# First layer's experts on rows sorted by expert, instead of every expert on every token

**Profile.** The page is one execution under the profiler, slowest core; times in us unless marked ns, Lnnn a source line. Parts: engine busy times, 40 slices in busy tenths (PEclk is TensorE's granted clock), DMA queues, the critical chain, the costliest instruction groups (busy, mean ns, idle before and its releaser), DMA issues. The chain is left out here.

```text
span 2166.2 us, 47592 instructions
## 1 busy us (share of the span) xinstructions
PE 1965.8 (91%) x18343; PEld 1368.9 (63%) x18343; DVE 1393.9 (64%) x3646; ACT 1115.4 (51%) x2760; POOL 659.2 (30%) x742
## 2 busy tenths in 40 slices
PE   5889999887899996998679988779999999999998
PEld 3656666576766764545465545557777777777665
DVE  4858888444555554566268862148888877777677
ACT  6847777422444543122244445257767767676222
POOL 4059600111100001017562261833333333333000
PEclk9779999899899997999875578979999999999999
DMA  1180210210100001502430013430000000000000
GB/s 51 40 40 2 28 14 2 60 19 13 58 1 1 1 1 48 172 12 40 67 130 2 23 59 94 36 106 1 2 1 2 1 1 2 1 2 1 6 15 20
DMA packets 114751, 63.69 MB, mean 29 GB/s; under 512 B 62392, under 2 KB 110048, under 8 KB 113376
## 3 DMA queue, kind: packets, MB, share of 16 engines
q1 hardware_dynamic: 102544, 51.85, 10.2%
q0 software_dynamic: 11264, 8.66, 2.9%
q10 hardware_dynamic: 720, 0.14, 0.0%
HBM read 36.76 MB, written 23.86 MB: 28 GB/s over the span
## 5 line engine op out<-in xcount | busy, mean ns | idle before, releaser
L3159 ACT ACTIVATE l_prob<-l_ps,l_neg_max 128x128 f32<-128x128 f32 (+1 forms) x512 | 208.2, 418 | 0.4 <-DVE l_neg_max L3255 0.4
L1749 DVE TENSOR_REDUCE l0a_peak<-l0a_ps 128x2 f32<-128x512 f32 x256 | 167.7, 687 | 59.2 <-PE l0a_ps L1616 57.4
L3022 POOL TENSOR_TENSOR l_prob<-l_prob,l_total 128x256 f32<-128x256 f32 x128 | 78.4, 612 | 358.5 <-DVE l_total L3261 358.5
L1706 ACT ACTIVATE l0a_prob<-l0a_pst 128x512 f32<-128x512 f32 x256 | 139.0, 596 | 81.8 <-PE l0a_pst L1621 81.1
L1616 PE MATMUL l0a_ps<-l0a_qk 32*128 32x256 f32 x1024 | 153.3, 415 | 5.9 <-DVE l0a_peak L1749 4.5
L689 ACT ACTIVATE l0e_hidden<-l0e_ph,l0f_b 128x512 f32<-128x512 f32 x128 | 87.8, 687 | 129.2 <-PE l0e_ph L600 129.2
L1621 PE MATMUL l0a_pst<-l0a_qk 32*128 32x256 f32 x1024 | 148.6, 406 | 0.2 <-ACT l0a_prob L1706 0.2
L3267 DVE COPY l_prob_t<-l_pt 128x768 f32<-128x768 f32 x128 | 122.5, 957 | 32.7 <-PE l_pt L3089 32.7
L610 PEld LDWEIGHTS l0e_py<-l0f_w,l0e_hidden 128*128 128x128 f32 x1024 | 119.7, 192 | 35.0 <-ACT l0e_hidden L689 32.6
L3023 POOL TENSOR_TENSOR l_prob<-l_prob,l_total 128x512 f32<-128x512 f32 x128 | 133.0, 1039 | 0.0
L610 PE MATMUL l0e_py<-l0f_w,l0e_hidden 128*128 128x128 f32 x1024 | 129.8, 280 | 0.3 <-ACT l0e_hidden L689 0.3
(11 more groups left out here) (545 smaller groups left out, 4887.6 us busy)
## 6 DMA issues: line engine op xcount, KB each, us to landing
l_band<-zero SPq DMA_DIRECT2D x16, 272.0 KB, 7.1
x_tok<-in_x_dram SPq DMA_DIRECT2D x2, 2048.0 KB, 8.0
l2f_w<-in_L_ffn_w_dram SPq DMA_DIRECT2D x2, 2048.0 KB, 10.0
l_rows<-l_band SPq DMA_DIRECT2D x16, 256.0 KB, 2.8
l1f_w<-in_L_ffn_W_dram SPq DMA_DIRECT2D x3, 1024.0 KB, 10.7
gd_tri<-gp_tri SPq DMA_DIRECT2D x8, 256.0 KB, 2.0
l0f_w<-gd_tri SPq DMA_DIRECT2D x8, 256.0 KB, 11.6
gd_tri<-l0f_w SPq DMA_DIRECT2D x8, 256.0 KB, 8.2
```

Of the source, the lines that this page charges most:

```text
L1706: act.activation(prob[:, (n // 2) % 2, 2 * (n % 2) + j, :, :].rearrange("p t s -> p (t s)"), pst[(2 * n + j) % 3][:, :, :].rearrange("p t ...
L1749: dve.tensor_reduce(to, ps[(2 * m + j) % 3][:, :, :], AX.X, ALU.max, negate=True).then_inc(max_ready, 1)
L3159: act.activation(prob[:, m % 4, h, cols], ps[m % 2][:, h, cols], ACT.Exp, bias=neg_max[:, m % 4, h, t:t + 1], accum_out=total[:, m % 4, h, ...
```

**Starting point.**

| what | value |
|---|---|
| time, median of three runs | 2152.17 us |
| the profiled execution (its span) | 2166.2 us |
| PE busy | 1965.8 us (91%) |
| DVE busy | 1393.9 us (64%) |
| ACT busy | 1115.4 us (51%) |
| POOL busy | 659.2 us (30%) |
| window of the recurrence, 425 to 538 us | 113.00 us |
| window of the experts, 581 to 840 us | 259.00 us |
| window of the last norms, 840 to 862 us | 22.00 us |

**Computes.**

```python
def _moe(x, gW, gb, W1, b1, W2, b2):
    ...
    gates = jax.nn.softmax(xf @ gW + gb, axis=-1)
    top2_scores, top2_idx = jax.lax.top_k(gates, 2)
    w = (jax.nn.one_hot(top2_idx, NUM_EXPERTS, dtype=xf.dtype) * top2_scores[..., None]).sum(1)
    h = jax.nn.relu(jnp.einsum('nd,edf->enf', xf, W1) + b1[:, None, :])
    y = jnp.einsum('enf,efd->end', h, W2) + b2[:, None, :]
    out = jnp.einsum('ne,end->nd', w, y)
    return out.reshape(B, T, d)
```

**Change tried.** The choice of experts moves into the recurrence: ln1 and the router run ahead of it, and VectorE ranks the experts and counts tokens there. Each token's row is written twice, by indirect transfers that GpSimd issues, to a list in memory that is sorted by expert and filled up to whole tiles of 128 rows. The list has two sets of 39 tiles (one for each half of the tokens), cleared ahead by 24 transfers. The experts then run on 39 pairs of tiles, whichever expert a tile belongs to: VectorE reads the number of the expert into a register and copies its weights and biases into a ring. Outputs go to a second list, and 64 indirect transfers gather them back. TensorE adds input and the two weighted outputs of each token with diagonal matrices. The closing norm's scale and shift move from VectorE to GpSimd.

```diff
+                nothing = c.zero[:, :, :].rearrange("p a b -> p (a b)")
+                part = TopTwo.TILES * D // TopTwo.CLEARS
+                empty = sent.rearrange("(p r) d -> p (r d)", p=P)
+                for n in range(TopTwo.CLEARS):
+                    sp.dma_start(empty[:, n * part:(n + 1) * part], nothing[:, 0:part]).then_inc(cleared, 16)
...
+class TopTwo:
+    E = 8
+    SETS = 2
+    BLOCKS = BLK // SETS
+    TILE = P
+    MOST = (2 * BLOCKS * P + E * (TILE - 1)) // TILE
+    TILES = SETS * MOST
+    CLEARS = 24
+    EARLY = 52
...
+                        if t == 1:
+                            pe.wait_ge(lane_ready, 1)
+                            chosen = r.lane.rearrange("p s e b -> p (s e b)")
+                            pe.matmul(pu[:, 0:2, :].rearrange("p g x -> p (g x)"), c.triu[:, :], chosen, start=True, stop=True)
+                            pe.matmul(pu[:, 2:4, :].rearrange("p g x -> p (g x)"), c.ones[:, :], chosen, start=True, stop=True)\
+                              .then_inc(places_ready, 1)
+                        else:
+                            keep_busy(pe, c, pu[:, 0, :], 10)
...
+                act.wait_ge(shifted, 1)
+                act.activation(r.prob, r.prob, ACT.Exp).then_inc(prob_ready, 1)
...
+                def shift():
+                    all_of = [P, BLK, E]
+                    link(dve.tensor_tensor(r.prob, r.logits, gate_b[:, :].unsqueeze(1).to_broadcast(all_of), ALU.add))
+                    link(dve.tensor_reduce(r.small, r.prob, AX.X, ALU.max))
+                    dve.tensor_tensor(r.prob, r.prob, r.small.unsqueeze(2).to_broadcast(all_of), ALU.subtract).then_inc(shifted, 1)
...
+                def compare():
+                    all_of = [P, BLK, E]
+                    dve.wait_ge(prob_ready, 1)
+                    link(dve.tensor_reduce(r.small, r.prob, AX.X, ALU.add))
+                    link(dve.reciprocal(r.small, r.small))
+                    link(dve.tensor_tensor(r.prob, r.prob, r.small.unsqueeze(2).to_broadcast(all_of), ALU.mult))
+                    for e in range(E):
+                        mine = r.prob[:, :, e:e + 1]
+                        if e + 1 < E:
+                            dve.tensor_tensor(r.beats[:, :, e + 1:, e], mine.to_broadcast([P, BLK, E - e - 1]), r.prob[:, :, e + 1:], ALU.is_ge)\
+                               .then_inc(ranked, 1)
...
+                def rank():
+                    dve.wait_ge(ranked, 2 + 2 * (E - 1))
+                    link(dve.tensor_reduce(r.rank, r.beats, AX.X, ALU.add))
+                    by_set = r.rank.rearrange("p (s b) e -> p s e b", s=r.SETS)
+                    dve.tensor_scalar(r.lane, by_set, 1.5, None, ALU.is_lt).then_inc(lane_ready, 1)
+                    link(dve.tensor_scalar(r.first, by_set, 0.5, None, ALU.is_lt))
...
+                def count():
+                    dve.wait_ge(places_ready, 1)
+                    earlier, here = (pu[:, 2 * n:2 * n + 2, :].rearrange("p g x -> p (g x)") for n in range(2))
+                    link(dve.tensor_tensor_scan(flat(r.seen), flat(r.fresh), here, 0.0, ALU.mult, ALU.add))
+                    link(dve.tensor_tensor(flat(r.place), flat(r.seen), here, ALU.subtract))
+                    dve.tensor_tensor(flat(r.place), flat(r.place), earlier, ALU.add).then_inc(places_read, 1)
...
+                shift()
                 save_scores(0, 0)
                 save_scores(0, 2)
+                compare()
                 for t in range(CH):
                     if t + 1 < CH:
                         save_scores(t + 1, 0)
                     if t > 0:
                         measure(t - 1)
                     take(t)
+                    if t == 0:
+                        rank()
                     if t + 1 < CH:
                         save_scores(t + 1, 2)
+                    if t == 1:
+                        count()
                     if t > 0:
                         scale(t - 1)
+                    if t == 1:
+                        settle()
+                    if t == 2:
+                        weigh()
                 measure(CH - 1)
                 scale(CH - 1)
                     pool.tensor_tensor(by_head(v_rest[:, t % 3, :, :]), by_head(v_tok[:, t % 2, :, :]),
                                        m.v_keep[:, t, :, :].unsqueeze(3).to_broadcast(wide), ALU.mult).then_inc(in_ready, 1)
+                def send(n):
+                    b, k = n // 2, n % 2
+                    pool.indirect_dma_start(r.sent[:, :], bass.IndirectOffsetOnAxis(r.slot[:, k, b:b + 1], 0), st.xn[:, b, :], None)\
+                        .then_inc(sent_sems[b // r.BLOCKS], 16)
                 prepare(0)
                 prepare(1)
-                for t in range(2, CH):
+                for t in range(2, 4):
                     prepare(t)
+                pool.wait_ge(ranked, 2 + 2 * (E - 1))
+                pool.wait_ge(lane_ready, 1)
+                pool.iota(r.begin[0:1, :], pattern=[[r.TILE, r.MOST]], base=0, channel_multiplier=0, allow_small_or_imprecise_dtypes=True)\
+                    .then_inc(begin_set, 1)
+                pool.wait_ge(slot_ready, 2)
+                done = 0
+                for t in range(4, CH + 1):
+                    more = 8 if t < CH else r.EARLY - done
+                    for n in range(done, done + more):
+                        send(n)
+                    done += more
+                    if t < CH:
+                        prepare(t)
...
+            r.scratch(st)
+            layer_norm(nc, c, "l0n1", st.g, st.xn, st.xnt, router=(gw, r.logits, "p b e -> p b e"),
+                       ready=((gates_fetched, 16 * len(gates)),), columns=columns)
...
+def sent_experts(nc, c, st, mem, r, w12, columns, closing, ready, sent_sems, x_in, x_fetched, fetch, fetched, blank, norm1, returned, spent):
+    PAIRS = r.TILES // 2
+    RING = 4
+    F = 2
+    FIRST = (r.MOST + 1) // 2
...
+            def by_act(i, j):
+                return j == 0 or i % 2 == 0
...
+                def load(i):
+                    if i == 0:
+                        sp.wait_ge(sent_sems[0], 32 * r.BLOCKS)
+                    if i == r.MOST // 2:
+                        sp.wait_ge(sent_sems[1], 32 * r.BLOCKS)
+                    if i >= RING:
+                        sp.wait_ge(turned, i - RING + 1)
+                    sp.dma_start(rows[:, i % RING, :, :], tiles_of(r.sent, i)).then_inc(loaded[i % RING], 16)
+                def store(i):
+                    sp.wait_ge(y_saved, i + 1)
+                    sp.dma_start(tiles_of(r.made, i), y[:, i % RING, :, :]).then_inc(stored[i % RING], 16)
+                for i in range(RING):
+                    load(i)
+                sp.dma_start(st.x[:, :, :], x_in).then_inc(x_fetched, 16)
+                for n in range(2):
+                    sp.dma_start(norms[:, n, :], closing[n]).then_inc(x_fetched, 16)
+                sp.wait_ge(blanked, len(blank))
+                for to, what in fetch:
+                    sp.dma_start(to, what).then_inc(fetched, 16)
+                for i in range(PAIRS + 3):
+                    if i + RING < PAIRS:
+                        load(i + RING)
+                    if i >= 3:
+                        store(i - 3)
...
+                def up(i):
+                    pe.wait_ge(xt_saved, i + 1)
+                    pe.wait_ge(w_copied, i + 1)
+                    if i >= 2:
+                        pe.wait_ge(relu_act, act_relus(i - 1))
+                        pe.wait_ge(relu_dve, dve_relus(i - 1))
+                    for j in range(2):
+                        for f in range(F):
+                            ins = pe.matmul(ph[2 * (i % 2) + j][:, f, :], w[:, i % RING, j, 0, f * P:(f + 1) * P], xt[:, i % 3, j * P:(j + 1) * P],
+                                            start=True, stop=True)
+                        ins.then_inc(up_ready, 1)
+                def down(i):
+                    pe.wait_ge(relu_act, act_relus(i + 1))
+                    pe.wait_ge(relu_dve, dve_relus(i + 1))
+                    if i >= 2:
+                        pe.wait_ge(y_saved, i - 1)
+                    for j in range(2):
+                        for f in range(F):
+                            ins = pe.matmul(py[i % 2][:, j, :], hidden[:, i % 2, j, f, :], w[:, i % RING, j, 1, f * P:(f + 1) * P],
+                                            start=(f == 0), stop=(f == F - 1))
+                    ins.then_inc(y_ready, 1)
+                def add_up(g):
+                    if g < 4:
+                        pe.wait_ge(relu_act, act_relus(PAIRS))
+                        pe.wait_ge(relu_dve, dve_relus(PAIRS))
+                    else:
+                        pe.wait_ge(normed, g - 3)
+                    pe.wait_ge(diag_ready, g + 1)
+                    pe.wait_ge(returned[g], 32 * GB)
+                    for j in range(GB):
+                        b, to = g * GB + j, ph[g % 4][:, j, :]
```

(224 more changed lines are left out.)

147 lines of the change are left out of this document (123 added, 24 removed).

**Outcome.** New time over old: 0.994, so faster.

The changed kernel takes 2138.23 us (median of five runs, 2133.61 to 2138.59) against 2150.93 us before: 0.994 of it, 95% interval 0.9924 to 0.9956. It is faster, by 12.7 us, where 2116 us was forecast, 36 us less than the 2152.17 us known then, with 2080 to 2160 us as the range.

The account below looks back on a forecast made before the run. VectorE was to bound the pairs, GpSimd the closing: a new stage of about 221 us, 54 us less than about 275 us, with 15 us paid back in the recurrence and 3 us for clearing and clocks, gave 2116 us, range 2080 to 2160 us.

Parts of the forecast that it names:

- The experts' old part is bound by TensorE, and 78 tiles in place of 256 shorten it; a pair costs VectorE 3.2 us, 133 us with the start: Experts: TensorE fills the old 259 us; VectorE then needs 3.2 us a pair, 125 us for 39 pairs, 8 us to start.
- TensorE's share: Pairs of tiles: about ten matmuls or transposes of 128 columns, some 2.4 us a pair, less than VectorE needs.
- The recurrence pays back 15 us, and 3 us go to clearing and to colder clocks: Recurrence: VectorE's choice work, some 20 us, delays products, 15 us on the path; clearing the list and colder TensorE clocks, 3 us.
- GpSimd then sets the pace: the closing takes 85 us and 3 us for the last store: Behind the pairs: 32 gathers at 1.0 us among norm work on GpSimd make 85 us, plus 3 us for the store.
- five groups at 12 us: Closing: GpSimd's gathers, norm work and scale and shift take about 12 us a group for five groups.
- a drained end of 20 to 25 us: Closing: a drained pipe after the five groups, 20 to 25 us within the 85 us.
- The scale and shift on GpSimd: Closing: scale and shift run on GpSimd with gathers and norm work, within about 12 us a group.
- Register reads and waits make a pair 4.6 us, and the gathers' tail is 100 us: Pairs and closing: strongest way to slower, pairs at 4.6 us and a 100 us tail give 2185 us; slower had 0.14.

**Why the prediction had the direction right and the size wrong.**

The main cause of the outcome: running only chosen experts took 131.5 us out of the experts' part (259 us to 127.5 us), and 115 us of that came back. Of these, 98 us are the closing, the two norms behind the experts. Before, they ran hidden behind the matmuls and only 17 us stuck out; now they come behind the last pair of tiles, together with the gathers of the second half and in an order in which engines wait for one another, and last 115 us. The other 17 us are the choice in the recurrence and what surrounds it. That leaves 17 us up to the scores of layer 1 in the profiles; the timed runs give 12.7 us.

- "The experts' old part is bound by TensorE, and 78 tiles in place of 256 shorten it; a pair costs VectorE 3.2 us, 133 us with the start": right. TensorE was busy 256.81 of 259 us, and the pairs with their start last 127.5 us. That the sum is so near is in part luck: in the steady part a pair takes about 2.9 us, and one wait of 13.4 us for rows, which the sum did not have, stands at the start. TensorE's share was put at 2.4 us a pair, though ten products at the 0.26 us given there make 2.6; it was busy 2.3, and nothing hung on it.
- "The recurrence pays back 15 us, and 3 us go to clearing and to colder clocks": right in size, in part by luck. The windows from the attention to the experts grew from 184 to 201 us, but that of the recurrence, where the 15 us were put, grew by 8 only, from 130 to 138 us, with VectorE busy 26 us more in it; the other 9 us lie in the norm, the router and the output around it. TensorE's granted clock did fall there, from 0.92 to 0.87 of full speed, a mean over both of its levels. How the 17 us divide between VectorE's choice, GpSimd's scatters and the clock was not tried.
- "GpSimd then sets the pace: the closing takes 85 us and 3 us for the last store": this step failed. The closing took 115 us. The 27 us that the sum was short are more than the 23 us by which the forecast missed; the pairs, 5.5 us shorter than forecast, gave some back. The sum had three terms: 3 us for the last store, five groups at 12 us, and a drained end of 20 to 25 us. In the trace, 7.6 us pass before GpSimd's first root (the reciprocal square root of a norm), which stands ahead of the gathers in its program and waits for matmuls and statistics. The part with gathers takes 67.7 us where 60 were put; there GpSimd did set the pace, at 13.0 us a group. And 39.8 us follow the last gather, the largest miss, because the last groups still take 10.4 us each although GpSimd then needs only 5.1 us a group.
- What stood in its place is a round trip. In one turn of the loop GpSimd's root waits for VectorE's statistics, ScalarE's normalization for VectorE's centring, VectorE's next statistics for ScalarE's gate, and GpSimd's second root for those. That trip, 10.4 us, lies so near GpSimd's own 13.0 us a group with gathers that taking away either alone gives little. With the late gathers left out, 40 us of GpSimd's time, the kernel fell from 0.994 to 0.986 of the time before, about 17 us; with the late gathers left out and the steps of the closing spread over seven turns of the loop it fell to 0.9729, about 45 us; with the steps spread and the gathers kept it came to 0.9907, whose interval overlaps that of the changed kernel.
- The prediction took it for granted that the closing goes at the pace of the busiest engine. With the closing of the kernel before moved behind its rounds, with no gathers and a spread order, it lasted 56 us and cost 32 us of time, 1.0148. So 39 of the 98 us are exposure itself. The other 59 us can be laid out by the closings measured: 71 us in the changed kernel with a spread order and no late gathers, so 15 us for what else differs between the two kernels, above all the summing of outputs with diagonal matrices and the work moved to GpSimd; 106 us with the gathers back, 35 us more; 115 us in its own order, 9 us more. In the other sequence the order is worth 27 us (71 to 98 us, no late gathers) and the gathers 17 us (98 to 115 us).
- The scale and shift on GpSimd, counted within its 12 us a group, took 2.5 us; with them put back on VectorE the kernel came to 0.9896 of the time before, with a closing 8 us shorter. That part of the change seems to have cost time, though the intervals of the two kernels just touch.
- "Register reads and waits make a pair 4.6 us, and the gathers' tail is 100 us", the rival for a slower kernel: its first half did not happen, its second half came longer still, at 115 us. In the steady part of the pairs the idle time of VectorE ahead of a weight copy, in which the read lies, is 0.45 to 0.77 us, and the copy takes 0.43 us where 0.68 us was the bound.

What stays open: the difference of some 5 us between the 17 us of the profiles and the 12.7 us of the timed runs. The stretch behind the scores varied from profile to profile by more than that, from 1286 to 1310 us.

**What to carry to other kernels.**

Before work that hides other work is made shorter, add up what it hides: here a cut of 131 us came with a closing 98 us longer, 39 us of it by exposure alone. Price such a tail by its round trip as well as by its busiest engine: list for one group which engine waits for which in program order, and if the trip is longer than any engine's work, spread a group's steps over more turns of the loop. When the trip and the busiest engine are close, removing either gives little: here the late gathers alone were worth 17 us and the order alone some 7 us, not clear of noise, and both together 45 us.

**What the runs showed of the hardware that was not expected.**

A small VectorE instruction can take as long as the GpSimd elementwise instruction that it runs beside. In the changed kernel the centring of the second norm, 128x4, took 1.23 us, ending with GpSimd's multiplication that had begun 0.04 us earlier; the same form of instruction for the closing norm, with no such work on GpSimd, took 0.16 us. The statistics at 804.32 us, whose one input lies in PSUM, took their usual 0.88 us under GpSimd's next instruction.

```profile
803.16 1.23 DVE L249 SCALAR_TENSOR_TENSOR norm_bias<-norm_mv,norm_rstd 128x4 f32<-128x4 f32 x1 [1.49 <-POOL norm_rstd L245]
...
807.08 0.16 DVE L1891 SCALAR_TENSOR_TENSOR l0x_centre<-l0x_mv,l0x_rstd 128x4 f32<-128x4 f32 x1 [1.47 <-POOL l0x_rstd L1941]
```

The same is seen in the recurrence: a comparison of 32 columns took 0.22 us alone and one of 32 columns 1.01 us at 450.02 us, under GpSimd's multiplication of 512 columns there. The Trainium skill, "SBUF — State Buffer", section "Who interferes with whom", states that a VectorE instruction with two inputs in SBUF contends with a GpSimd instruction that reads SBUF, that the port pair which they share is an exclusive lock, and that the order of issue decides which of the two blocks. The trace agrees: both inputs of the centring lie in SBUF, and it ended when GpSimd's instruction did. With scale and shift put back on VectorE, the centring at 746.24 us took 0.16 us.
